# Late transposes and energies behind the first convolution; last weighting of small attention in the next step

**Trace summary.** One profiled execution on the slowest core, in us unless ns is written; L12 is line 12 of the kernel. 1 busy time (PEld: TensorE's weight loads), 2 busy tenths in 40 slices (PEclk: granted clock), 3 DMA queues, 4 the chain that ended last, 5 costly groups with the idle time before them and its releaser, 6 DMA issues.

```text
span 905.5 us, 15618 instructions; the slowest of 8 cores (904.5 to 905.5 us)
## 1 busy us (share of the span) xinstructions
PE 843.5 (93%) x6132; PEld 390.3 (43%) x6132; DVE 644.0 (71%) x1183; ACT 533.8 (59%) x888; POOL 527.9 (58%) x321
## 2 busy tenths in 40 slices
PE   5899899899999999999989999998999999999997
PEld 2444466343333333334644435654333433343464
DVE  8788456887888788645677865578787878785433
ACT  6477633276676667675646774324676667667633
POOL 7422333399888988863311233334989888988400
PEclk9799999799999999999999999996999999999999
DMA  4000000000000000000100000000000000000001
GB/s 111 1 0 1 12 13 0 1 2 1 2 1 2 13 2 1 2 1 12 24 13 12 1 1 1 0 1 1 2 2 1 1 1 2 1 1 2 1 12 35
DMA packets 3529, 6.65 MB, mean 7 GB/s; under 512 B 1280, under 2 KB 1536, under 8 KB 3456
## 3 DMA queue, kind: packets, MB, share of 16 engines
q1 hardware_dynamic: 3232, 5.61, 2.6%
q10 hardware_dynamic: 224, 0.04, 0.0%
HBM read 3.56 MB, written 2.10 MB: 6 GB/s over the span
## 4 chain that ended last, share of the span: by engine, by line
PE 79%; DVE 12%; ACT 5%; issue 3%; POOL 1%; DMA 0%; ACTq 0%; DVEq 0%
PE acc L648 31%; PE work L648 29%; PE ring L648 18%; DVE mx L1443 4%; DVE mx L1499 2%; ACT probs L1219 2%; DVE y_pad L1561 1%; DVE c_pad L1565 1%; PE acc L975 1%; DVE y_pad L1552 1%; DVE keys L1704 1%; ACT coarse L1133 1%; DMA wi<-in_w_in 0%; ACT probs L1198 0%; ACT y_pad L1133 0%
## 5 line engine op out<-in xcount | busy, mean ns | idle before, releaser
L1219 ACT ACTIVATE probs<-work 128x512 f32<-128x512 f32 x512 | 281.1, 598 | 110.8 <-PE work L648 106.6
L648 PE MATMUL acc<-probs,pt_ct 64*64 64x512 f32 x2048 | 288.4, 602 | 6.4 <-ACT probs L1219 5.9
L1443 DVE TENSOR_REDUCE mx<-ring 128x1 f32<-128x512 f32 x320 | 211.5, 681 | 74.2 <-PE ring L648 73.6
L597 POOL TENSOR_TENSOR duos<-probs 128x1024 f32<-128x1024 f32 x90 | 211.8, 2354 | 68.4 <-ACT probs L1219 53.2
L648 PE MATMUL work<-x_in,keys 64*64 64x512 bf16 x1024 | 171.5, 387 | 12.3 <-ACT probs L1219 11.7
L1443 DVE TENSOR_REDUCE mx<-work 128x1 f32<-128x512 f32 x192 | 130.3, 678 | 25.3 <-PE work L648 25.3
L648 PE MATMUL ring<-keys,x_in 64*64 64x512 bf16 (+1 forms) x576 | 113.4, 401 | 10.0 <-DVE mx L1443 8.2
L648 PEld LDWEIGHTS work<-x_in,keys 64*64 64x64 bf16 x1024 | 58.6, 107 | 109.5 <-issue 53.7
L648 PEld LDWEIGHTS acc<-probs,pt_ct 64*64 64x64 f32 x2048 | 84.4, 133 | 43.9 <-ACT probs L1219 29.8
L648 PE MATMUL work<-y_pad,w 128*128 128x512 f32 x288 | 87.2, 434 | 2.2 <-DVE y_pad L1552 2.2
L1499 DVE TENSOR_REDUCE mx<-ring 128x1 f32<-128x512 f32 x116 | 76.1, 687 | 17.3 <-PE ring L648 16.5
(11 more groups left out here) (169 smaller groups left out, 1108.0 us busy)
## 6 DMA issues: line engine op xcount, KB each, us to landing
x_in<-in_x SPq DMA_DIRECT2D x8, 256.0 KB, 4.2
out<-quads SPq DMA_DIRECT2D x16, 128.0 KB, 2.3
pc<-in_w_c SPq DMA_DIRECT2D x1, 576.0 KB, 4.8
pc<-in_w_c2p SPq DMA_DIRECT2D x1, 288.0 KB, 5.2
pc<-in_w_c2c SPq DMA_DIRECT2D x1, 288.0 KB, 5.8
idn<-in_ident SPq DMA_DIRECT2D x1, 64.0 KB, 5.6
wi<-in_w_in ACTq DMA_DIRECT2D x1, 32.0 KB, 4.2
proj_v<-in_w_v SPq DMA_DIRECT2D x2, 16.0 KB, 3.8
```

Of the source, the lines that this page charges most:

```text
L597: nc.gpsimd.tensor_tensor(duos[:, :, :], *halves, ALU.add).then_inc(duo_ready, 1)
L648: return nc.tensor.matmul(o, a, r, start=start, stop=stop)
L1219: nc.scalar.activation(probs[:, t % 8, :], score_bank(c, t), ACT.Exp).then_inc(exp_done, 1)
L1443: v.tensor_reduce(mx[:, par, lt, kc:kc + 1], bank, AX.X, ALU.max).then_inc(max_done, 1)
```

**Starting point.**

| | before |
|---|---|
| time, median of 3 runs (lowest to highest) | 937.43 us (908.27 to 994.89) |
| the profiled execution: its own time, span | 907.38 us, 905.5 us |
| PE busy | 843.5 us (93%) |
| DVE busy | 644.0 us (71%) |
| ACT busy | 533.8 us (59%) |
| POOL busy | 527.9 us (58%) |
| chain that ended last, by engine | PE 79%, DVE 12%, ACT 5%, issue 3%, POOL 1% |
| `pt_ct` copies by DVE (L1759), `acc` transposes by TensorE (L975) | in both images, 16 and 64 instructions |

**Computes.**

```python
# layer 0: attention over max-pooled keys ("small attention"), 4096 queries x 1024 keys
beta = softmax(einsum('bcs,bct->bst', theta, phi))
x = gamma * einsum('oc,bchw->bohw', w_o, einsum('bct,bst->bcs', g, beta)) + x
# layer 1
p = relu(bn(conv3x3(x, w_pam1)));  c = relu(bn(conv3x3(x, w_cam1)))     # "first convolution"
p = pam(p)        # q, k from p; softmax(q k) over 4096 x 4096; gamma * v attn + p
e = einsum('ncl,ndl->ncd', c, c)                                        # "energy", 64 x 64
c = gamma * einsum('ncd,ndl->ncl', softmax(max(e) - e), c) + c
p = relu(bn(conv3x3(p, w_pam2)));  c = relu(bn(conv3x3(c, w_cam2)))
out = einsum('oc,nchw->nohw', w_out, p + c) + b_out
```

**Patch.** Transposes of chunks 0 to 3 and energies 0 to 2 stay inside the first convolution. Transposes 4 to 7 and energies 3 to 7 are issued behind it, in the order of `TAIL_PE`; the four late copies to `pt_ct` are ACT's instead of DVE's, and late transposes alternate between `acc` bank 1 and `work` bank 2. The third visit of units in a convolution chunk comes after the last tap instead of the one before. In small attention a step starts with a unit and two score pairs, and the last weighting of a step (`w3`) is issued in the next step, as `v`.

```diff
-UNIT_TAPS = (2, 10, 16)
+UNIT_TAPS = (2, 10, 17)
-PE_STEP0 = "s0 u0 o s1 u1 u0 s2 w0 u1 u0 w1 r1 u2 s3 u0 u1 p w2 w3"
+PE_STEP0 = "o u0 s0 s1 v u1 u0 s2 w0 u1 u0 w1 r1 u2 s3 u0 u1 p w2"
-DVE_STEP1 = "... u u u z y u u u f u u u u u"
+DVE_STEP1 = "... u u u z u y u u f u u u u u"
+TR_DVE = 4
+TAIL_PE = "t4 q l0 l1 t5 l2 l3 e3 e4 t6 e5 l4 l5 t7 l6 l7 e6 r e7"
+TAIL_ACT = "a4 Q a5 R a6 a7 r"
+TAIL_DVE = "l0 l1 L l2 l3 K l4 l5 l6 l7 f"
...
+        def tr_bank(c):
+            return acc[:, 1, :] if c < TR_DVE or (c - TR_DVE) % 2 == 0 else work[:, 2, :]
...
+                    elif kind == "v" and c:
+                        weigh_pair(b, 0, c - 1, 1 - c % 2, PAIRS[0] - 1)
...
             def transposes(b, c):
-                if c >= 1:
-                    pe.wait_ge(tr_copied, b * NCH + c)
+                if 1 <= c <= TR_DVE:
+                    pe.wait_ge(tr_copied, b * TR_DVE + c)
+                elif c == TR_DVE + 1:
+                    pe.wait_ge(rest_ready, b * NCH + NCH - 1)
+                elif c > TR_DVE:
+                    pe.wait_ge(tr_late, b * (NCH - TR_DVE) + c - 1 - TR_DVE)
...
                 for c in range(NCH):
                     attend0(b, c)
+                weigh_pair(b, 0, NCH - 1, 1, PAIRS[0] - 1)
...
                 for c in range(1, NCH):
                     conv1(b, c)
-                    transposes(b, c - 1)
-                    if c >= 2:
+                    if c - 1 < TR_DVE:
+                        transposes(b, c - 1)
+                    if 2 <= c < TR_DVE + 1:
                         energy(b, c - 2)
-                late = list(FIRST_LATE)
-                query_key(b, last_keys)
-                for unit in late[0:QT]:
-                    first_unit(b, unit)
-                transposes(b, last_keys)
-                energy(b, last_keys - 1)
-                for unit in late[QT:]:
-                    first_unit(b, unit)
-                pe.wait_ge(max_done, tile_no(b, 1, 0, TILES[1] + 2))
-                max_row(b, 1, 0, 0, work[:, 0, :])
-                energy(b, last_keys)
+                for token in TAIL_PE.split():
+                    # t: transposes, e: energy, q: query_key, l: first_unit, r: the row of maxima
...
+            def transposed(b, c):              # on ACT, for chunks 4 to 7
+                act.wait_ge(tr_ready, b * NCH + c + 1)
+                nc.scalar.copy(pt_ct[:, QT * c:QT * (c + 1), :],
+                               tr_bank(c).rearrange("p (t c) -> p t c", t=QT)).then_inc(tr_late, 1)
...
-                qk_out(b, NCH - 1)
-                row(b, 1, 0, None)
+                # TAIL_ACT: a: transposed, Q: first half of qk_out, R: second half, r: row
...
-                    transposed(c - 1)
-                first_units(FIRST_LATE[0:2])
-                leave_rest(last_keys)
-                first_units(FIRST_LATE[2:3])
-                split_keys(last_keys)
-                first_units(FIRST_LATE[3:])
-                finish_max(b, 1, 0, 0)
-                transposed(last_keys)
+                    if c - 1 < TR_DVE:
+                        transposed(c - 1)
+                # TAIL_DVE: l: first_units, L: leave_rest, K: split_keys, f: finish_max
```

More of the change, by code:

```diff
@@ L127 @@
 ACT_STEP1 = "e k e e e e e e e e e e e e e e e e e e e e y e e e e e e e e e r e e"
-DVE_STEP1 = "u u k u u u u u u u u n0 u c u u n1 u n2 u n3 u u u u u u u u u z y u u u f u u u u u"
+DVE_STEP1 = "u u k u u u u u u u u n0 u c u u n1 u n2 u n3 u u u u u u u u u z u y u u f u u u u u"
 PE_LAST1 = ("P1 x x p x x x w x w x x w x S x w A x x w x T x w x x w x x w x x w x m x w x x w x x w x x w x x w "
@@ L341, in build @@
         tr_copied = sem("tr_copied")
+        tr_late = sem("tr_late")
         energy_ready = sem("energy_ready")
@@ L968, in transposes @@
             def transposes(b, c):
-                if c >= 1:
-                    pe.wait_ge(tr_copied, b * NCH + c)
+                if 1 <= c <= TR_DVE:
[4 more added lines that the diff above has]
+                    pe.wait_ge(tr_late, b * (NCH - TR_DVE) + c - 1 - TR_DVE)
                 for i in range(QT):
                     t = QT * c + i
-                    last = nc.tensor.transpose(acc[:, 1, i * P:(i + 1) * P], pc[:, t * P:(t + 1) * P], idn[:, :])
+                    last = nc.tensor.transpose(tr_bank(c)[:, i * P:(i + 1) * P], pc[:, t * P:(t + 1) * P], idn[:, :])
                 last.then_inc(tr_ready, 1)
@@ L982, in energy @@
                     pe.wait_ge(y0_split, duet_no(b, 4))
-                pe.wait_ge(tr_copied, b * NCH + c + 1)
+                if c < TR_DVE:
+                    pe.wait_ge(tr_copied, b * TR_DVE + c + 1)
+                else:
+                    pe.wait_ge(tr_late, b * (NCH - TR_DVE) + c + 1 - TR_DVE)
                 for i in range(QT):
@@ L1101, in _ @@
                     conv1(b, c)
-                    transposes(b, c - 1)
-                    if c >= 2:
+                    if c - 1 < TR_DVE:
+                        transposes(b, c - 1)
+                    if 2 <= c < TR_DVE + 1:
                         energy(b, c - 2)
-                late = list(FIRST_LATE)
-                query_key(b, last_keys)
-                for unit in late[0:QT]:
-                    first_unit(b, unit)
-                transposes(b, last_keys)
-                energy(b, last_keys - 1)
-                for unit in late[QT:]:
-                    first_unit(b, unit)
-                pe.wait_ge(max_done, tile_no(b, 1, 0, TILES[1] + 2))
-                max_row(b, 1, 0, 0, work[:, 0, :])
-                energy(b, last_keys)
+                for token in TAIL_PE.split():
+                    kind, arg = token[0], int(token[1:] or 0)
+                    if kind == "t":
+                        transposes(b, arg)
+                    elif kind == "e":
+                        energy(b, arg)
+                    elif kind == "q":
+                        query_key(b, last_keys)
+                    elif kind == "l":
+                        first_unit(b, FIRST_LATE[arg])
+                    elif kind == "r":
+                        pe.wait_ge(max_done, tile_no(b, 1, 0, TILES[1] + 2))
+                        max_row(b, 1, 0, 0, row_bank(0))
                 for c in range(NCH):
@@ L1298, in conv1_out, with qk_out, qk_first @@
                                      scale=bn[:, 0, 4:5]).then_inc(pc_ready, 1)
-            def qk_out(b, c):
+            def transposed(b, c):
+                act.wait_ge(tr_ready, b * NCH + c + 1)
+                nc.scalar.copy(pt_ct[:, QT * c:QT * (c + 1), :],
+                               tr_bank(c).rearrange("p (t c) -> p t c", t=QT)).then_inc(tr_late, 1)
+            def qk_out(b, c, stages=(0, 1)):
+                if 0 in stages:
+                    qk_first(b, c)
+                if 1 in stages:
+                    act.wait_ge(rest_ready, b * NCH + c + 1)
+                    affine(second[:, c % 2, :], rest[:, c % 2, :], scale=col[:, LAST:LAST + 1]).then_inc(second_ready, 1)
+            def qk_first(b, c):
                 act.wait_ge(qk_ready, b * NCH + c + 1)
@@ L1312, in qk_out @@
                        bias=bqk_m[:, :]).then_inc(qk_coarse, 1)
-                act.wait_ge(rest_ready, b * NCH + c + 1)
-                affine(second[:, c % 2, :], rest[:, c % 2, :], scale=col[:, LAST:LAST + 1]).then_inc(second_ready, 1)
             def conv2_out(b, c, par):
@@ L1366, in _ @@
                     conv1_out(b, c)
-                qk_out(b, NCH - 1)
-                row(b, 1, 0, None)
+                for token in TAIL_ACT.split():
+                    if token[0] == "a":
+                        transposed(b, int(token[1:]))
+                    elif token in "QR":
+                        qk_out(b, NCH - 1, (0,) if token == "Q" else (1,))
+                    elif token == "r":
+                        row(b, 1, 0, None)
                 for c in range(NCH):
@@ L1778, in _ @@
                     first_units(units[4:])
-                    transposed(c - 1)
-                first_units(FIRST_LATE[0:2])
-                leave_rest(last_keys)
-                first_units(FIRST_LATE[2:3])
-                split_keys(last_keys)
-                first_units(FIRST_LATE[3:])
-                finish_max(b, 1, 0, 0)
-                transposed(last_keys)
+                    if c - 1 < TR_DVE:
+                        transposed(c - 1)
+                for token in TAIL_DVE.split():
+                    kind, arg = token[0], int(token[1:] or 0)
+                    if kind == "l":
+                        first_units(FIRST_LATE[arg:arg + 1])
+                    elif kind == "L":
+                        leave_rest(last_keys)
+                    elif kind == "K":
+                        split_keys(last_keys)
+                    elif kind == "f":
+                        finish_max(b, 1, 0, 0)
                 if b:
```

**Predicted.** TensorE was taken to bound the first convolution, DVE and ACT the chain behind it. From 907.4 us, 4.8 (convolution less chain), 2 (clock) and 3 (small attention) less give 897.6, say 898 us; range 886 to 910.

**After the run.** Change in run time: -0.49%.

| | before | after |
|---|---|---|
| time, median of 6 runs each (lowest to highest) | 908.65 us (907.82 to 994.89) | 904.70 us (903.91 to 941.26) |
| ratio after / before, 95% interval | | 0.9951 [0.9927, 0.9975] |
| the profiled execution: its own time, span | 907.38 us, 905.5 us | 904.65 us, 902.9 us |
| PE busy | 843.5 us (93%) | 847.9 us (94%) |
| DVE busy | 644.0 us (71%) | 641.6 us (71%) |

The kernel became 0.49% faster, about 4.4 us of 908.65 (2.3 to 6.6 by the interval; the two medians differ by 3.95 us), where 9.4 us had been forecast. The ratio leaves out disturbed executions, which the highest times of both rows are.

The account below looks back on a forecast made before the run.

Parts of the forecast that it names:

- the convolution: First convolution: transposes and energies taken off TensorE's path save 2.9 us per image.
- the clock: Some 10 us at 1.2 GHz behind the convolution: a fuller TensorE may keep 2.4 GHz, 1 us per image, 2 in all.
- small attention: Last weighting leaves its 0.52 us wait for ACT's exponentials, next scores start earlier: 0.2 us in each of 16 steps, 3 us.
- The gaps between chunks: First convolution: a 1.14 us block of transposes and energy leaves two gaps between chunks, saving 2.3 us per image.
- An energy less ahead of the last queries and keys: First convolution's end: one energy fewer between last tap and last chunk's queries and keys, saving 0.6 us per image.
- The chain behind the convolution: Behind the convolution, DVE and ACT form the path; moved work mostly fits TensorE's holes, costing about 0.5 us per image.
- The wait that was named: Behind the convolution: one more maximum precedes the key split and DVE then waits for a unit, about 0.5 us.
- the way in which the forecast said that the clock could turn against it: The 1.2 GHz stretch starts later, reaching TensorE-bound work behind 184 us; with moved matmuls delaying late units, 5 us lost per image.

**Why the prediction was wrong.**

The outcome first: the kernel became 4.4 us faster (0.9951), and the range of 886 to 910 us held the 904.7 us, but the forecast gain of 9.4 us was more than twice what came. Nearly all of the gain lies in the first convolution, 1.9 us in each image, because TensorE was what bounded it and work was taken off it: without the block of transposes and energy the way from one chunk to the next fell from 7.43 to 6.84 us. Three terms of the forecast were too high, by about 2 us each over both images: the convolution (5.8 us forecast, 3.8 measured, 1.3 of it by an edit that the forecast left out), the clock (2 us, nothing), and small attention (3 us, about 1). The time inside the range is partly luck, as two things that the prediction left out gave 2 us back.

**The gaps between chunks: mis-sized by half.** The prediction gave back the whole 1.14 us of transposes and energy in two gaps per image. Measured: 0.59 us each (7.43 to 6.84 us). The block had hidden ACT's relu of the chunk before, on which the queries and keys behind the second tap (a product of the 3x3 convolution) wait; with the block gone TensorE waits 0.39 us at that spot. With the queries and keys two taps later the same gap took 6.18 us and the kernel 903.04 us, so the wait is shown and not only read. The dependency was there to be read in the kernel before, where the relu ran from 153.84 to 154.62, under the transposes and the energy, and the next tap started at 154.78:

```profile
153.84 0.78 ACT L1297 ACTIVATE pc<-work,bn 128x512 f32<-128x512 f32 x1 [1.59 <-PE work L648]
```

A block that is taken out gives back its length only if nothing else was running under it.

**An energy less ahead of the last queries and keys: worth 0.1 us, not 0.6, for the same reason.** With only the transposes and energies moved, and all else as before, TensorE waited 0.43 us for the last relu. What did bring the last keys forward is a line that the prediction left out, the two maximum units put behind the last tap: with them back ahead of it the last relu came 0.72 us later and the last keys 0.63 us. They are work that fits under the relu. So the sum of the convolution, 2.9 us per image, missed less than its terms: 1.9 us, of which 0.6 is owed to a term that was not in it. With only the transposes and energies moved the kernel took 906.74 us against 908.28.

**The chain behind the convolution: about the size that was forecast, with a term that was not in it.** Forecast 0.5 us longer; measured 0.41 us from the last queries and keys to the first exponential (11.86 to 12.27), with 12.02 to 12.49 us by core. The wait that was named is there: DVE waited 0.48 us for a unit behind the key split. But the split is later and longer too. It starts 0.47 us behind the end of ACT's rounding, held by a second maximum, and takes 1.31 us on every core and in both images, where it took 0.69 before:

```profile
167.16 0.69 DVE L1752 TENSOR_TENSOR keys<-part,coarse 64x512 bf16<-64x512 f32 x1 [0.19 <-ACT coarse L1133]
```

In the kernel after:

```profile
166.52 1.31 DVE L1797 TENSOR_TENSOR keys<-part,coarse 64x512 bf16<-64x512 f32 x1
...
167.88 0.60 PE L658 MATMUL ring<-keys,x_in 64*128 64x512 bf16 x2 [0.54 <-DVE keys L1797]
168.31 2.49 DVE L1488 TENSOR_REDUCE mx<-ring 128x1 f32<-128x512 f32 x4 [0.48 <-PE ring L658]
```

The split ends 0.97 us later behind the last queries and keys than before. As fewer maxima are left behind it (four, five before), the last of them ends only 0.62 us later. Why the split takes longer is open.

**The clock: forecast 2 us, measured nothing in the sum.** The stretch at 1.2 GHz did get shorter, from 13.7 us to 6.8 or 10.2 by core and image, but it also starts later, 170.5 to 173.5 us instead of 168.2 to 169.9 in the first image. The cores of one execution show what this gave and took, in the second image of the kernel after. Where the low stretch began at the first exponential or behind it, that exponential came 12.02 or 12.03 us behind the last queries and keys; where it began 3 us ahead, 12.48 or 12.49. So the clock gave back up to 0.46 us in the chain. But one core that had its 10.2 us wholly behind the first exponential took 30.79 us from there to the 33rd, where one with 6.8 us behind it took 29.93: 0.86 us lost. From the last keys to the 33rd exponential that makes 42.82 and 41.95 us; the median was 42.42, against 41.80 before. That difference, 0.62 us, is as large as what DVE's chain had lost, with nothing left over for the clock. So the way in which the forecast said that the clock could turn against it was partly true: a low stretch that ends later reaches into work that TensorE bounds. The Trainium skill (TensorE: Matmul & The Clock Gate, HAM oscillation — how this bites in real kernels) describes a kernel whose matmuls start cold after each wait and counts the cost as the whole cold time at half the rate. Here the rows agree that a sparse stretch is followed by a low one (TensorE busy 8.00 of 11 us, then 10 us at a granted clock of 0.53), but 10.2 us at the low level cost only 0.5 to 0.9 us more than 6.8 us did; DVE was busy 8.57 of those 10 us.

**Small attention: 3 us forecast, about 1 us found, and the row was misread.** The 0.52 us that the prediction took as a wait for ACT in each of 16 steps is the weight-load queue's. TensorE's own row stood over it without a hole, in the kernel before:

```profile
50.23 1.94 PE L648 MATMUL acc<-probs,gt 128*64 128x512 f32 x8
```

Eight instructions of weightings follow each other from 50.23 to 52.10, with the queue's wait ending at 50.94 inside. The Trainium skill (Perfetto Trace Analysis, Tensor Engine Instruction) says that weight loads can be pulled ahead of matmuls in flight and that a matmul's end is a model; an idle weight-load queue is then no idle TensorE, and the trace agrees. TensorE did wait for ACT's exponentials in the last step alone, 0.19 and 0.64 us in each image. The new order removed these: the way from the seventh step's exponentials to the eighth's fell from 7.98 to 7.36 us, and 0.29 us went again at the end. With the old order put back the 0.83 us of waits returned, and the kernel took 906.0 us, 1.3 more; the stages from before to after add up to 0.5 us for small attention, so about 1 us is all that can be said.

The plain steps gained nothing, 8.80 us before and after. There the new order removed a hole of 0.36 us in which a unit waited for DVE to free its bank (two units took 0.82 us from their start to the next product, where two scores take 0.46), and paid for it: the last weighting of a step, now issued in the next one, became a fourth group of fp32 products in the step, whose edges cost 0.35 us. That is read from the starts of records: two groups of four take 2.02 us where one of eight takes 1.87; the first unit behind a group 0.34 instead of 0.23; the last score ahead of it 0.32 instead of 0.23. With the two weightings put side by side, the edges were saved, the waits for DVE and ACT came back, and the kernel took 909.23 us. What the order does ahead of the first image's second step is open: a new wait of 0.88 us for a unit's bank is in the trace, but that stretch differs by a microsecond between kernels with equal orders.

**Left out of the prediction: DVE's swap in large attention.** One maximum moved between the two splits of the mixed rows took 2.7 us of waits off TensorE in one image's attention and shortened it by 0.36 us; with the swap undone the 176.15 us of before came back.

**What to carry to other kernels.**

Before counting a removed block as saved, list what ran under it on other engines and what the next instruction waits for: here a 0.78 us relu under a 1.14 us block took half of the gain, and a shift of the consumer by two taps gave it back in these gaps, though it cost 0.76 us per image in an earlier chunk. Work off the critical path can be worth its place: a weighting that filled the time until a bank came free paid for the edges it cost, and putting it beside its like lost 4.5 us. Read holes from TensorE's own rows and not from those of its weight loads, look at every step and not at one, and price every line of a diff, also those that look like tuning; here two one-token edits, of a tap and of DVE's order, made about 2 us.

**What the runs showed of the hardware.**

- A change between the fp32r scores and the fp32 weightings on TensorE has a price. In small attention an fp32r product with 512 columns starts 0.23 us behind the last; it takes 0.32 us if an fp32 product follows, and 0.34 us as the first behind one; an fp32 group of four instructions takes 1.01 us, one of eight 1.87 us. Together some 0.35 us for each group more. The 0.34 us are not special to fp32: a unit behind a hole (53.84 to 54.18 in the kernel before) and a tap behind the bf16 units (155.52 to 155.87 with the queries two taps later) take as long.
- The stretches at 1.2 GHz behind the convolution came as 6.8, 10.2 or 13.7 us, and cores of one execution differed in them by 3.4 us. With where they fell, that spread the time from the last keys to the 33rd exponential from 41.95 to 42.82 us in the second image of the changed kernel.
- The same DVE instruction, the split of the last keys, took 0.69 us on all cores in the kernel before and 1.31 us in the kernel after; the splits of the other chunks took 0.68 to 0.86 us in both.
